# Order of the first transposes, of three mask loads and of GpSimd's row additions in a spiking residual layer with attention

## What was changed

The units 4 to 7 (pairs 2 and 3) are turned and evicted ahead of the first weight, Wt, on TensorE and ScalarE. On the SP queue, the wait ahead of the mask's first row and first quarter is also for the gather of pair 14, and quarters 1 to 3 wait for the gather of pair 15 and the last scan (before, quarter 1 waited for nothing more than quarter 0, quarter 2 for the scan before the last but one, quarter 3 for the last scan). GpSimd waits for the spike additions of all 32 units before its row additions.

```diff
@@ SP queue
                 load_x(1, 3)
+                gathered(UNITS // PAIR - 2)
                 sp.wait_ge(s_vend, (B * NC - B) * G)
                 for half in range(2):
                     sp.dma_start(row0[slab(half), :], row0_pairs[:, half * CHUNK:(half + 1) * CHUNK]
                                  .to_broadcast([SLAB, CHUNK])).then_inc(s_row0, 16)
                 load_mask(0)
+                gathered(UNITS // PAIR - 1)
+                sp.wait_ge(s_path, UNITS)
                 load_mask(1)
-                sp.wait_ge(s_path, UNITS - 2)
                 load_mask(2)
-                sp.wait_ge(s_path, UNITS)
                 load_mask(3)
@@ GpSimd
                     if h == 13:
                         fill(1)
+                pool.wait_ge(s_x1T, UNITS)
                 add_rows(0)
                 add_rows(1)
@@ ScalarE
                 pair_evict(0)
                 pair_evict(1)
-                weight_evict(wtT, USE_WT)
                 pair_evict(2)
                 pair_evict(3)
+                weight_evict(wtT, USE_WT)
                 carry(0)
@@ TensorE
                 pair_in(0)
                 pair_in(1)
+                pair_in(2)
+                pair_in(3)
                 pe.wait_ge(s_const, 7)
                 pe.wait_ge(s_wt, 16)
                 weight(wstage, USE_WT)
@@
                 last.then_inc(s_tp, 1)
-                pair_in(2)
-                pair_in(3)
                 pe.wait_ge(s_wq, 16)
```

## The program it belongs to

```python
def spikes(inputs, state):                 # inputs x: (2, 2048, 512), state: cond (2, 512)
    rates = relu(inputs) * 0.001
    def step(voltage, rate_t):             # one step for each of the 2048 positions
        for _ in range(4):
            voltage = voltage + rate_t
            spikes = floor(voltage)
            voltage = voltage - spikes
        return voltage, spikes             # only the last of the four counts
    _, s = scan(step, state, swapaxes(rates, 0, 1))
    return swapaxes(s, 0, 1) / 0.001

x = x + spikes(x, cond)
# attention: 16 heads of 32; the query is one vector per head for all positions
q, k, v = (x @ W.T split into heads for W in (Wq, Wk, Wv));  tp = (cond @ Wt.T)
qmod   = sum_s (tp . q_s) q_s
scores = qmod . k_s / sqrt(32), masked by mask (2048 x 2048)
out    = x + (softmax(scores) @ v) @ Wo.T
```

## Where the time went without the edit

| | |
|---|---|
| time, median of 3 runs | 273.52 us (271.45 to 275.35) |
| the profiled execution: its time / its span | 276.2 us / 274.2 us |
| VectorE busy | 222.7 us (81% of the span) |
| TensorE matmul busy | 147.3 us (54%) |
| ScalarE busy | 136.8 us (50%) |
| GpSimd busy | 88.9 us (32%) |

### Its profile

How to read it: one execution, slowest core, us unless ns; L and a number is a source line. 1 busy time by engine, 2 the same in 40 slices (tenths; PEclk the granted TensorE clock), 3 DMA queues, 4 the chain that set the end, 5 groups by cost and what they waited for, 6 DMA issues and landing times. The chain is left out here.

```text
span 274.2 us, 3574 instructions
## 1 busy us (share of the span) xinstructions
PE 147.3 (54%) x1128; PEld 97.5 (36%) x1128; DVE 222.7 (81%) x516; ACT 136.8 (50%) x209; POOL 88.9 (32%) x119
## 2 busy tenths in 40 slices
PE   3398575804860185084850197357871047989500
PEld 2278475604550154062220173133640044335200
DVE  1999299989997999999999999999967996332630
ACT  4632986597879369335263779296340004122100
POOL 6063005122231416213141305143137994000350
PEclk9999996885698568568595569855598559999955
DMA  6817053805131340000000000000491664000195
GB/s 163 297 17 290 2 191 115 295 14 166 28 125 26 129 153 1 0 0 3 0 0 1 0 4 0 0 1 2 153 422 47 232 227 154 2 0 4 54 379 186
DMA packets 14679, 26.64 MB, mean 97 GB/s; under 512 B 1656, under 2 KB 3904, under 8 KB 14144
## 3 DMA queue, kind: packets, MB, share of 16 engines
q1 hardware_dynamic: 13632, 26.35, 27.0%
q0 software_dynamic: 1024, 0.02, 0.3%
HBM read 17.98 MB, written 8.39 MB: 96 GB/s over the span
## 5 line engine op out<-in xcount | busy, mean ns | idle before, releaser
L530 POOL DMA_INDIRECT rstar<-in_x_dram,goods x32 | 38.0, 1188 | 89.4 <-DVE goods L806 84.5
L766 DVE TENSOR_TENSOR_SCAN arena<-arena,vend 128x1024 f32<-128x1024 f32 x24 | 56.3, 2348 | 8.3 <-issue 8.1
L586 ACT ACTIVATE arena<-arena 128x2056 uint8<-128x2056 f32 x24 | 46.1, 1921 | 23.7 <-DVE arena L874 22.3
L231 PE MATMUL pbk<-ident,xT 128*128 128x128 f32 x192 | 40.1, 365 | 17.8 <-ACT wvT L555 6.5
L570 ACT ACTIVATE arena<-pin 128x1024 f32<-128x1024 f32 x32 | 33.3, 1041 | 16.6 <-PE pin L231 16.6
L231 PEld LDWEIGHTS pbk<-ident,xT 128*128 128x128 f32 x192 | 30.8, 190 | 26.1 <-issue 7.2
L502 POOL TENSOR_TENSOR xn<-xn,arena 128x512 f32<-128x512 f32 x21 | 28.0, 1372 | 33.5 <-ACT arena L656 33.5
L242 PE MATMUL pAP<-xT,U 128*32 128x128 f32 x256 | 15.5, 420 | 41.9 <-DVE xT L884 39.1
L231 PE MATMUL pin<-ident,xn 128*128 128x128 f32 x128 | 25.1, 351 | 6.6 <-ACT xT L577 5.2
L242 PEld LDWEIGHTS pAP<-xT,U 128*32 128x32 f32 x256 | 11.2, 167 | 45.1 <-DVE xT L884 41.0
L231 PEld LDWEIGHTS pin<-ident,xn 128*128 128x128 f32 x128 | 19.6, 183 | 14.4 <-issue 9.4
(11 more groups left out here) (140 smaller groups left out, 220.2 us busy)
## 6 DMA issues: line engine op xcount, KB each, us to landing
xn<-in_x_dram SPq DMA_DIRECT2D x7, 1024.0 KB, 7.0
arena<-in_mask_SxS_bk_dram SPq DMA_DIRECT2D x4, 1024.0 KB, 7.8
out_dram<-xn SPq DMA_DIRECT2D x4, 1024.0 KB, 4.4
out_dram<-xn SPq DMA_DIRECT2D x7, 512.0 KB, 4.5
xn<-in_x_dram SPq DMA_DIRECT2D x4, 256.0 KB, 3.8
xT<-in_L_cond_Wt_dram SPq DMA_DIRECT2D x1, 1024.0 KB, 9.2
xT<-in_L_cond_Wq_dram SPq DMA_DIRECT2D x1, 1024.0 KB, 5.4
xT<-in_L_cond_Wv_dram SPq DMA_DIRECT2D x1, 1024.0 KB, 5.5
```

The costliest lines, as they stand in the source:

```text
L231: last = nc.tensor.transpose(dst[:, i * P:(i + 1) * P], s, ident[:, :])
L530: nc.gpsimd.indirect_dma_start(xstar[:, u:u + 1], None, x_flat, bass.IndirectOffsetOnAxis(ap=place[:, u:u + 1], axis=0), element_offset=ch ...
L586: nc.scalar.activation(spilt, rest_of(u).unsqueeze(2).to_broadcast([P, CHUNK + 2, SUB]), ACT.Copy, accum_out=vend[:, u // G, u % G:u % G + ...
L766: nc.vector.tensor_tensor_scan(path[:, u % 2, 2:PATH], rate_of(u), rate_of(u), begin, ALU.add, ALU.add).then_inc(s_path, 1)
```

## A guess before measuring

VectorE was taken as the bound, late at the start, before the last chain and within it, then a tail of hand-overs. Terms summed to -18.0 us: 276.2 to 258.2, less 2.7 to the median, 255.5 us; range 250.5 to 262.5.

## Measured

The edit saved 6.8% of the run time.

Faster: the median is 254.34 us (253.69 to 256.83), that of the kernel before on the same chip 274.44 us (271.45 to 279.8). The ratio is 0.9319, 95% interval 0.9205 to 0.9432. The profiled execution took 254.09 us, its span is 252.2 us; before it was 276.2 and 274.2.

The account below looks back on a forecast made before the run.

Parts of the forecast that it names:

- the sum: Whole kernel: -5.1 - 3.0 - 12.0 + 3.0 - 0.9 = -18.0 us.
- Part 1: At the start: ScalarE's carry begins sooner, so the scan of unit 4 starts at 28.2, not 33.32: -5.1 us.
- rival A: Start's gain lost: Wt's product, Wq or the product behind it come late, VectorE waits in pair 2; 260.6 us, chance 0.13.
- so it ends at 20.0 to 21.6: At the start: when TensorE's turning of Wt ends, with its product then ending at 27.0 to 28.6.
- Part 2: Ahead of the last chain: last gather lands in 2.7 us, at 204.3 instead of 207.3, moved mask loads hidden: -3.0 us.
- Rival C: Last gather: the change doesn't free it, it takes 5.8 us for another reason than the quarters; 258.5 us, chance 0.05.
- Part 3: Last pair's chain on VectorE, freed of GpSimd's additions, takes 3.6 us instead of 15.6: -12.0 us.
- Where the collision goes: In the tail: GpSimd's additions slow VectorE's casts and checks, scores come late: +3.0 us, bounds 0 and +6.2.
- rival B: VectorE bounds the tail: all checks pay and mid_q waits 2.3 us for quarter 2's casts; 261.0 us, chance 0.12.
- The rule weighed in the prediction: Tail: VectorE and GpSimd share SBUF ports under an exclusive lock; three checks pay, reductions not: about 2.6 us in all.
- Part 4: Last chunk turned back: TensorE's shorter rest keeps the higher clock, 32 products take 1.08 us, not 1.93: -0.9 us.
- Rival D: Slower: the tail runs at TensorE's lower clock, at most 24.45 us more, 280.9 us; chance 0.04.

Follow-up runs that it names:

- E6: The kernel before with only pairs 2 and 3 turned and evicted ahead of Wt: 271.28 us, ratio 1.0.
- E2: The changed kernel with the mask loads back in their old place: 261.36 us, ratio 0.9527.
- E4: The kernel before with the mask loads moved and nothing else: 259.76 us, ratio 0.948.
- E5: The kernel before with only GpSimd's wait ahead of its row additions: 265.76 us, ratio 0.9835.
- E1: The changed kernel without GpSimd's new wait ahead of its row additions: 255.13 us, ratio 0.9347.
- E8: The changed kernel with three more checks on VectorE ahead of the last two mask casts: 259.06 us, ratio 0.9556.
- E10: The kernel before with 145 transposes of the identity filling TensorE's rest ahead of the last chunk: 275.63 us, ratio 1.022.
- E9: The changed kernel with mask loads in their old place and 28 identity transposes in TensorE's rest ahead of the last chunk: 257.63 us, ratio 0.9547.
- E11: The kernel before with 17 identity transposes in TensorE's rest ahead of Wt: 273.01 us, too scattered for a ratio.

## Afterwards

### Why the prediction held, and where its steps did not

The time, 254.34 us, lies 1.2 us under the forecast and in its own range; the sum was 4.0 us short in the profile (18.0 against 22.0). That the time came out closer than the sum is luck: the prediction took off 2.7 us because the profiled execution before lay that far above its median, and the one after lies at its median (254.09 us).

**Part 1, the start.** Right in the profile: -5.1 forecast, -5.13 at the scan and -5.2 at the last gather, so it was kept through all pairs. Wt's product ends at 25.86, ahead of VectorE's request at 28.02, so rival A did not come. In the times of E6 no more than 2.3 us of it shows, and none by its ratio. The step "so it ends at 20.0 to 21.6" was a little pessimistic; the product began at 19.61.

**Part 2, the mask loads.** -3.0 forecast, -3.2 measured. The last casts found their masks: 9.11 us for six casts, in one run without a wait, and mid_q 0.56 us behind them. Rival C falls. What the step missed is that it does more than free the gather (E2, E4).

**Part 3, the last chain.** -12.0 forecast, -12.3 measured, and put down to one edit, where either of two brings it: the wait on GpSimd alone frees the chain (E5), the mask loads alone do too (E4), and beside them the wait is worth 0.8 us (E1). The prediction had what it needed: the gather at 204.3 by Part 2, a chain of 3.4 us, GpSimd's start at 207.21. Put side by side, 204.3 + 3.4 = 207.7 says that the chain is all but through when GpSimd starts. The three parts were costed against the kernel before, each by itself, and not each against the kernel with the others in it. For the sum this made no difference; for the question which edit to keep it made all of it.

**Where the collision goes.** The step that failed, in size: +3.0 was taken, 0 was measured on the path. Mid_q to the end of the casts takes 6.55 us (211.76 to 218.31), where the prediction had 8.0 with half the checks slowed and 11.1 with all of them. The three comparisons took 0.39, 1.01 and 0.97 us, not 1.2 each, the three reductions 0.16 to 0.19, the casts 1.6 each. TensorE's hand-overs take 6.89 us, and so cover all of it, with 0.34 us to spare, and rival B did not come. The collision is real (E8) and falls just inside a wait that was there before. The cover is thin: in E4 the first check took 1.04 us, and VectorE was the bound.

The rule weighed in the prediction, from the Trainium skill ("SBUF — State Buffer", section "Who interferes with whom"), has three of the six checks pay and the reductions not. This trace agrees in the main: reductions at 0.16 to 0.19 us beside GpSimd's additions, the copy of the scores from PSUM at 0.74 us, as before, and two of the three comparisons at about 1 us, the first at 0.39. The 2.6 us that were estimated by that rule did not come on the path either.

**Part 4, the clock.** -0.9 forecast, -1.6 measured: L242 took 1.08 us as expected, and the steps behind it gained too, a little past the bound of -1.5 that was given. E10 has the same gain up to L263 in the kernel before, from the filled rest alone.

**Rival D** was priced as a danger of the changed kernel and did not come there: 1.00 from the last spikes to the scores. Its mechanism is real in the kernels with the late gather: it cost 4.8 us in E2, as E9 shows, and by the windows as much in E5. The reason given against it, that the rest gets shorter, does not hold by itself: rests of 3.4 and 4.4 us (E2, E5) cost more in the tail than the 16.44 us of before did (21.3 us to the scores against 18.1). What helped was a rest of 0.92 us. A short rest alone is no warrant either (E10).

### What to carry to other kernels

When a change has several parts, cost each of them against the kernel with the others in it, and put the starts and ends of colliding work side by side: here a load 3 us out of the way took with it a collision of 12 us. A slowed operation costs nothing as long as it ends before the hand-over that it runs beside, so look for that end before pricing the slowdown. And look at how long TensorE rests ahead of a serial stretch; what the rest itself costs may be less than what the clock behind it does (in E2 3.3 us for the gather and 4.8 for the clock).

### What the runs showed that was not expected

The clock after a rest: rests of 3.4 to 4.4 us were followed by 0.62 and 0.63, and then by 0.76 and 0.81, up to the scores (E2, E5); TensorE's idle time of 4.24 us in E8 was followed by 0.62 too. After a rest of 0.22 or 0.92 us it was 1.00 (E9, changed kernel). After 0.76 us it was 1.00 at first and fell to 0.58 some 8 us later, from 230.4 to 234.0 us (E10).

In E9 and E10 TensorE did nothing but 4-byte transposes of the identity just ahead of the tail, 3.22 and 15.99 us of them, and the next products were at the higher level: 1.08 us. The Trainium skill ("TensorE: Matmul & The Clock Gate", section "Part 4: PE-mode transpose") has it that transposes don't count as busy in the way that matmuls do. By that rule E9 should have stayed at E2's clock; the measurement decides otherwise for the transposes of this kernel.

Two-column steps of VectorE take 0.14 to 0.2 us alone and 1.2 beside GpSimd's two-input additions, a copy within one partition 1.01 us (L985; 0.21 before), a cast of 2048 columns 1.5 to 1.76 us (0.65 alone): about 1 us more for each, with little regard to its size. The first check paid less (0.39; 1.04 in E4).

The two transfers of a gather, of one number for each partition, land in 2.5 us in the kernel after, where the one 1 MB load issued ahead of them has already landed, and in 5.8 with four issued ahead; the slowest single one took 7.1 us (E11).
